# Two attention heads interleaved by pairs of time groups, x tiles 4 to 7 loaded earlier, and the first unit's values summed in four banks

### What does this kernel compute?

```python
xn = layernorm(x)                                   # x: (8, 2048, 1024)
q, k = xn @ wq, xn @ wk * 128 ** -0.5               # 8 heads of 128
v, g = xn @ wv, xn @ wg                             # 8 heads of 256
qr, kr = rotary(q), rotary(k)
qk = (qr @ kr^T) * mask                             # causal, a decay for each head
qk = qk / clip(|row sum of qk|, 1)
out = qk @ v
out = out * rsqrt(mean(out * out, axis=-1) + 1e-5)  # for each head
s = (silu(g) * out) @ wo                            # wo: (2048, 1024)
f = int8_matmul(quantise(xn), quantise(rhs))        # rhs: (1024, 1024), absmax scales
x = x + s * silu(f)
```

### What was edited?

The units' order becomes (head, group): (0,0) (0,1) (1,0) (1,1) (0,2) (0,3) (1,2) (1,3), and from head 2 on head by head as before. While heads 0 and 1 take turns, head 1's state lies in the third output bank, and the outputs of tiles 8 to 31 (units 2 to 7) use two banks in turn. The x tiles 4 to 7 are loaded ahead of the value weights of head 0; before unit 1's loop TensorE does the query and key fills of units 0 and 1 with the transposes of tiles 4 to 7 between them, then unit 0's values in four banks, first over the contraction's first half and then over its second. Tiles 8 to 15 are loaded and transposed two a unit, in units 1 to 4. The weights of heads 1 and 2 are loaded at other points; the cast of head 0's value weights is shared out in another way. In VectorE's order the second mask of a unit comes ahead of the side reduction (rhs blocks, then row extremes of x), the reduction's second part goes behind the second `ztile`, and `rope_sin` ahead of the third floor. The scale rows are made later in their units, and TensorE's wait for their copy moves to the next unit's first scores.

```diff
-NU = 32
+
+UNITS = [(h, 2 * j + k) for j in range(2) for h in range(2) for k in range(2)] + \
+    [(h, tg) for h in range(2, H) for tg in range(4)]
+NU = len(UNITS)
...
 
+def head_tile(t):
+
+    h, tg = UNITS[t // 4]
+    return h, 4 * tg + t % 4
+
+
+TILE_AT = {head_tile(t): t for t in range(4 * NU)}
+
+STATES = [t for t in range(4 * NU) if head_tile(t)[1] < NT - 1]
+STATE_AT = {t: m for m, t in enumerate(STATES)}
+
+PAIR0, PAIR1 = TILE_AT[(1, 0)], TILE_AT[(1, NT - 1)] + 1
+
+
+def out_bank(t):
+    return t % 2 if PAIR0 <= t < PAIR1 else t % 3
+
+
+def out_bank_used(t):
+
+    return max((n for n in range(t) if out_bank(n) == out_bank(t)), default=None)
+
+
+
+FILLS = [(0, 0), (0, 1), (1, 0), (1, 1)] + [(u, k) for u in range(2) for k in range(2, 6)] + \
+    [(u, k) for u in range(2, NU) for k in range(6)]
+FILL_AT = {f: n for n, f in enumerate(FILLS)}
+
+
+def slot_fills(u):
+
+    return (None, 2, 3, 4, 5, None) if u == 1 else (0, 1, 2, 3, 4, 5)
+
+
+def fill_bank(u, k):
+
+    return k - 2 if u == 0 and k >= 2 else k % 2
+
+
+def fill_before(n):
+
+    return max((m for m in range(n) if fill_bank(*FILLS[m]) == fill_bank(*FILLS[n])), default=None)
+
+
+
+X_T = {0: (4, 5, 6, 7), 1: (8, 9), 2: (10, 11), 3: (12, 13), 4: (14, 15)}
+X_N = {1: (9, 10), 2: (11, 12), 3: (13, 14), 4: (15,)}
+
+
 def rhs_block(u):
 
...
             uses.append(("k", u - 1))
-        if u < 3:
-            uses += [("x", 4 * u + 4), ("x", 4 * u + 5)]
+        uses += [("x", i) for i in X_T.get(u, ())[:2]]
         if u >= 2:
             uses.append(("z", u - 2))
-        if u < 3:
-            uses += [("x", 4 * u + 6), ("x", 4 * u + 7)]
+        uses += [("x", i) for i in X_T.get(u, ())[2:]]
         if rhs_block(u - 1) is not None:
...
-    stb = sb("stb", 2 * VW, BF16)
+    stb = sb("stb", 4 * VW, BF16)
...
+    def proj_bank(u, k):
+        n = fill_bank(u, k)
+        return ps_p[n] if n < 2 else ps_o[n - 2]
+
+    def state_bank(h):
+        return (ps_o[2] if h == 1 else ps_s)[:, 0:257]
...
-        x_loads(s, 0)
+        x_loads(s, range(4))
         s.dma_start(out=wqk_f, in_=d_wqk[0]).then_inc(s_wf[0], 16)
+        x_loads(s, range(4, 8))
         for k in range(2):
             s.dma_start(out=wvg_f[:, 2048 * k:2048 * k + 2048], in_=d_wvg[0][:, 2048 * k:2048 * k + 2048]
                         ).then_inc(s_wf[1 + k], 16)
         s.dma_start(out=cs[:, 0:1024], in_=d_cs[:, 0:1024]).then_inc(s_cs[0], 16)
-        x_loads(s, 1)
         s.dma_start(out=cols, in_=d_cols).then_inc(s_col, 16)
-        s.dma_start(out=idf, in_=d_id).then_inc(s_col, 16)
         s.dma_start(out=msk, in_=d_msk).then_inc(s_msk, 16)
+        s.dma_start(out=cs[:, 1024:2048], in_=d_cs[:, 1024:2048]).then_inc(s_cs[1], 16)
         for u in range(NU):
             p = u % 2
 
-            s.wait_ge(s_drn, 6 * u + 2)
+            s.wait_ge(s_drn, FILL_AT[(u, 1)] + 1)
             if u >= 2:
                 s.wait_ge(s_rope, u - 1)
             s.dma_start(out=sw[0:64, p, :], in_=qk[64:128, p, :]).then_inc(s_swp[p], 16)
             s.dma_start(out=sw[64:128, p, :], in_=qk[0:64, p, :]).then_inc(s_swp[p], 16)
             if u == 0:
-                s.dma_start(out=cs[:, 1024:4096], in_=d_cs[:, 1024:4096]).then_inc(s_cs[1], 16)
-                x_loads(s, 2)
+                x_loads(s, range(8, 10))
             if u == 1:
+                x_loads(s, range(10, 12))
+                s.dma_start(out=idf, in_=d_id).then_inc(s_idf, 16)
+            if u == 2:
 
                 s.wait_ge(s_cA, 2)
-                s.wait_ge(s_cD, 2)
-                x_loads(s, 3)
+                s.wait_ge(s_cD, 3)
+                x_loads(s, range(12, 14))
+                s.dma_start(out=cs[:, 2048:4096], in_=d_cs[:, 2048:4096]).then_inc(s_cs[2], 16)
+            if u == 3:
+                x_loads(s, range(14, 16))
...
+            if u == 0:
+                for i in range(4, 8):
+                    rstd(i)
+
+                g.wait_ge(s_wf[2], 16)
+                head_wqk(g, 1)
+                head_wvg(g, 1, 0)
+                head_wvg(g, 1, 1)
+                rstd(8)
             if u >= 2:
                 factor(4 * u - 5)
             if u >= 1:
                 factor(4 * u - 4)
+            if u in X_N:
+                rstd(X_N[u][0])
+            if u >= 1:
                 factor(4 * u - 3)
-            if u == 0:
-                for i in range(4, 10):
-                    rstd(i)
-            elif u < 3:
-                rstd(4 * u + 6)
+            if u in X_N and len(X_N[u]) > 1:
+                rstd(X_N[u][1])
+            if u >= 1:
                 factor(4 * u - 2)
-                rstd(4 * u + 7)
-                if u == 1:
-                    rstd(12)
-                    rstd(13)
-            if u >= 3:
-                factor(4 * u - 2)
-            if u == 1:
-                head_wqk(g, 1)
-            if u == 2:
-                head_wvg(g, 1, 0)
-                head_wvg(g, 1, 1)
-            if 4 <= u < 28 and u % 4 < 3:
+            if u == 6:
+
+                g.wait_ge(s_fill, 6 * 6)
+                head_wqk(g, 2)
+                head_wvg(g, 2, 0)
+            if u == 7:
+                head_wvg(g, 2, 1)
...
         def rope_cos(u):
-            v.wait_ge(s_drn, 6 * u + 2)
+            if u in (0, 1, 4):
+                v.wait_ge(s_cs[min(u, 2)], 16)
+            v.wait_ge(s_drn, FILL_AT[(u, 1)] + 1)
+            if u:
+
+                v.wait_ge(s_rope, u)
             step(v.tensor_tensor(t1.rearrange("p (b t) -> p b t", b=2),
                                  qk[:, u % 2, :].rearrange("p (b t) -> p b t", b=2),
                                  cs_of(u, 0), ALU.mult))
...
         v.wait_ge(s_wf[0], 16)
         v.tensor_copy(wqk[0][:, 4:8, :], wqk_f[:, 1024:2048].rearrange("p (c f) -> p c f", c=4)
                       ).then_inc(s_cD, 1)
+        stats(4)
+        stats(5)
+        normalise(4)
+        stats(6)
+        normalise(5)
+        stats(7)
+        normalise(6)
+        normalise(7)
         v.wait_ge(s_wf[1], 16)
         v.tensor_copy(wvg[0][:, 0:4, :], wvg_f[:, 0:2048].rearrange("p (c f) -> p c f", c=4)
                       ).then_inc(s_cD, 1)
-
-        stats(4)
-        stats(5)
-        normalise(4)
-        v.wait_ge(s_cs[0], 16)
+        v.wait_ge(s_wf[2], 16)
+        v.tensor_copy(wvg[0][:, 6:8, :], wvg_f[:, 3072:4096].rearrange("p (c f) -> p c f", c=2)
+                      ).then_inc(s_cD, 1)
         rope_cos(0)
-        normalise(5)
-        stats(6)
-        stats(7)
-        normalise(6)
         rope_sin(0)
-        normalise(7)
+        rope_cos(1)
         stats(8)
-        stats(9)
         normalise(8)
-        normalise(9)
-        v.wait_ge(s_col, 32)
-        v.wait_ge(s_cs[1], 16)
+        v.wait_ge(s_col, 16)
         v.wait_ge(s_msk, 16)
         for u in range(1, NU + 1):
             a = u - 1
-            i = 4 * u + 6
+            xn = X_N.get(u, ())
             mask(4 * a)
             keys(a)
             if a >= 1:
@@ -611,40 +690,34 @@
                 ztile(4 * a - 1)
             if u == NU:
                 quantise(2)
+            mask(4 * a + 1)
             side_first(u)
-            mask(4 * a + 1)
-            if u < NU:
+            if 1 < u < NU:
                 rope_cos(u)
             floor(4 * a)
-            side_second(u)
+            if xn:
+                stats(xn[0])
             if u == NU:
                 v.wait_ge(s_bD, 2)
                 ffn_drain(0)
             mask(4 * a + 2)
             ztile(4 * a)
...
-            if u < 3:
-                stats(i)
+            if xn:
+                normalise(xn[0])
             mask(4 * a + 3)
             ztile(4 * a + 1)
-            if u < 3:
-                normalise(i)
-            floor(4 * a + 2)
-            if u < 3:
-                stats(i + 1)
+            side_second(u)
+            if len(xn) > 1:
+                stats(xn[1])
             if u < NU:
                 rope_sin(u)
             if u == NU:
                 ffn_drain(1)
-            if u < 3:
-                normalise(i + 1)
-            if u == 1:
-                stats(12)
-                stats(13)
+            floor(4 * a + 2)
             ztile(4 * a + 2)
-            if u == 1:
-                normalise(12)
-                normalise(13)
+            if len(xn) > 1:
+                normalise(xn[1])
             if u == R0 + NC:
                 diagonals(0)
...
+            sl = VW * (2 * (h % 2) + i % 2)
+            s.wait_ge(s_sF, STATE_AT[t] + 1)
+            s.activation(stb[:, sl:sl + 257], state_bank(h), AF.Copy,
                          scale=float(D_H[h] ** (128.0 * (i + 1) - 1024.0))).then_inc(s_st, 1)
...
         x_tile(3)
+        for b in range(2):
+            half(0, b)
+        for i in range(4, 8):
+            x_tile(i)
+        for b in range(2):
+            half(1, b)
         s.wait_ge(s_wf[2], 16)
-        s.copy(wvg[0][:, 4:8, :], wvg_f[:, 2048:4096].rearrange("p (c f) -> p c f", c=4)
```

(245 more changed lines are left out.)

44 lines of the change are left out of this document (3 added, 41 removed).

### Where does the old version spend its time?

How to read it: one execution, slowest core, us unless ns; L and a number is a source line. 1 busy time by engine, 2 the same in 40 slices (tenths; PEclk the granted TensorE clock), 3 DMA queues, 4 the chain that set the end, 5 groups by cost and what they waited for, 6 DMA issues and landing times.

```text
span 658.0 us, 12635 instructions; the slowest of 8 cores (652.3 to 658.0 us)
## 1 busy us (share of the span) xinstructions
PE 610.9 (93%) x3520; PEld 312.1 (47%) x3520; DVE 358.1 (54%) x773; ACT 300.7 (46%) x806; POOL 196.3 (30%) x349
## 2 busy tenths in 40 slices
PE   1777899999999999999999999999999999999997
PEld 0334445444444455545555545555444444444443
DVE  6477634665655665556665666565662434343421
ACT  2535655555665564555555555555662222222210
POOL 2124423343432332333242233233322222222223
PEclk9978989999999999999999999999999999999999
DMA  8944333441343354144335243366561323232212
GB/s 233 298 154 147 59 69 81 102 109 50 82 86 77 81 120 90 49 91 104 97 81 103 68 121 81 80 150 125 86 156 41 110 91 111 82 112 81 81 49 80
DMA packets 24289, 66.83 MB, mean 102 GB/s; under 512 B 3104, under 2 KB 3360, under 8 KB 23840
## 3 DMA queue, kind: packets, MB, share of 16 engines
q1 hardware_dynamic: 18944, 50.80, 25.1%
q0 software_dynamic: 5136, 15.21, 14.2%
q10 hardware_dynamic: 144, 0.03, 0.0%
HBM read 64.45 MB, written 8.39 MB: 111 GB/s over the span
## 4 chain that ended last, share of the span: by engine, by line
PE 82%; DVE 5%; issue 4%; DMA 3%; POOL 2%; ACT 2%; SPq 1%; POOLq 0%; DVEq 0%; ACTq 0%
PE psP L878 29%; PE psO L1040 17%; PE psP L875 15%; PE psP L956 8%; PE psT L833 5%; DMA zt_r<-x_tm 3%; PE psO L915 3%; PE psS L931 2%; PE psO L911 2%; DVE sm L500 1%; PE psC L890 1%; POOL ep L351 1%; ACT xn_r L683 1%; DVE scb L440 1%; DVE bst L419 1%
## 5 line engine op out<-in xcount | busy, mean ns | idle before, releaser
L878 PE MATMUL psP<-wt_r,xn_r 128*128 128x512 bf16 x1024 | 241.6, 379 | 0.1
L878 PEld LDWEIGHTS psP<-wt_r,xn_r 128*128 128x128 bf16 x1024 | 93.8, 97 | 93.4 <-issue 0.3
L875 PE MATMUL psP<-xn_r,wt_r 128*128 128x512 bf16 x512 | 128.5, 397 | 5.0 <-ACT xn_r L683 5.0
L349 POOL TENSOR_TENSOR ep<-ep 128x1 f32<-128x1 f32 x128 | 35.7, 279 | 268.6 <-DVE ep L455 268.6
L1040 PE MATMUL psO<-xn_r,zt_r 128*128 128x512 bf16 x512 | 114.9, 379 | 0.0
L464 DVE SCALAR_TENSOR_TENSOR zs<-psO,ep,gs 128x256 bf16<-128x256 f32 x128 | 61.7, 482 | 69.0 <-POOL ep L351 68.4
L716 ACT CAST vt<-psP 128x256 bf16<-128x256 f32 x128 | 47.8, 373 | 105.5 <-PE psP L878 90.1
L351 POOL TENSOR_TENSOR ep<-ep,sm 128x1 f32<-128x1 f32 x128 | 86.3, 674 | 18.5 <-POOL ep L349 0.4
L440 DVE TENSOR_TENSOR scb<-psC,msk 128x128 bf16<-128x128 f32 x128 | 36.8, 287 | 86.8 <-PE psC L890 86.7
L875 PEld LDWEIGHTS psP<-xn_r,wt_r 128*128 128x128 bf16 x512 | 50.0, 101 | 61.0 <-issue 14.4
L399 POOL TENSOR_TENSOR wt_r<-sw_r,wt_r 128x512 f32<-128x512 f32 x32 | 40.4, 1263 | 124.6 <-DVE sw_r L670 124.6
(11 more groups left out here) (67 smaller groups left out, 638.7 us busy)
## 6 DMA issues: line engine op xcount, KB each, us to landing
zt_r<-x_tm SPq DMA_DIRECT2D x16, 512.0 KB, 9.6
sw_r<-qk_r SPq DMA_DIRECT2D x64, 128.0 KB, 2.3
xs<-x_tm SPq DMA_DIRECT2D x16, 512.0 KB, 3.5
wt_r<-x_tm SPq DMA_DIRECT2D x16, 512.0 KB, 3.7
out<-wt_r SPq DMA_DIRECT2D x32, 256.0 KB, 2.1
wt_r<-wvg POOLq DMA_DIRECT2D x14, 512.0 KB, 5.3
xs<-rhsT SPq DMA_DIRECT2D x8, 512.0 KB, 3.5
xn_r<-wo POOLq DMA_DIRECT2D x4, 1024.0 KB, 10.3
```

The source lines that it names most:

```text
L875: ins = t.matmul(b[:, 0:512], wqk[h % 2][:, c, 128 * k:128 * k + 128], xnT[:, tg, c, :], start=(c == 0), stop=(c == NC - 1))
L878: ins = t.matmul(b[:, 0:512], xnT[:, tg, c, 128 * (k - 2):128 * (k - 2) + 128], wvg[h % 2][:, c, :], start=(c == 0), stop=(c == NC - 1))
```

### What were the times without the change?

| what | before |
| --- | --- |
| time, median of 3 runs | 659.53 us (658.89 to 659.54) |
| profiled execution, its own time | 659.88 us |
| profiled execution, span of the slowest core | 658.0 us (cores 652.3 to 658.0) |
| TensorE busy (PE, matmuls) | 610.9 us, 93% |
| TensorE weight loads (PEld, overlapping) | 312.1 us, 47% |
| VectorE (DVE) / ScalarE (ACT) / GpSimd (POOL) busy | 358.1 / 300.7 / 196.3 us |
| chain that ended last, share by engine | PE 82%, DVE 5%, issue 4%, DMA 3%, POOL 2%, ACT 2% |

### What was predicted before the run?

The prediction took TensorE, busy for 93% of the span, to set the end. Its terms, 11 (start) + 2 (masks) - 3 (output banks) - 2.5 (late weights), gave 7.5 us faster: 652 us, range 645 to 658.

### What happened to the run time?

Change in run time: -1.4%.

| what | before | after |
| --- | --- | --- |
| time, median | 659.41 us (4 runs, 658.89 to 659.54) | 649.88 us (4 runs, 648.71 to 651.01) |
| ratio after / before | | 0.9857 (95% interval 0.9838 to 0.9876) |
| span of the slowest core in the profiled execution | 658.0 us | 648.5 us (cores 640.2 to 648.5) |
| TensorE matmuls busy | 610.9 us, 93% | 599.8 us, 92% |
| VectorE / ScalarE / GpSimd busy | 358.1 / 300.7 / 196.3 us | 356.7 / 297.5 / 169.4 us |

The change is 9.5 us faster.

The account below looks back on a forecast made before the run.

Parts of the forecast that it names:

- The start: Up to unit 4: tiles 4 to 7 land before the value weights; unit 4 starts at 85.5 instead of 97.8, about 11 us.
- Unit 1's remaining values: In the start, after both units' queries and keys and unit 0's values: they start at 48 us and end at 58.5.
- units 2 and 3 take 12.7 us each plus two tiles' transposes: In the start: units 2 and 3 need no new x and take the steady unit's 12.7 us each plus two tiles' transposes.
- The order: In VectorE's units: masking before the side reduction may return 2 of the 6.4 us that outputs wait for masks.
- nearly all the idle time lies in the first 100 us: TensorE over the whole span: busy for 93% of it, with nearly all its idle time in the first 100 us.
- two output banks: Units 2 to 7: each output waits for the tile two before; where the rhs reduction delays that tile, 3 us lost in all.
- late weights: Head 2's last value weights, asked for at unit 7's end, take 5.3 us, landing about 2.5 us after their first matmul.

### Why the prediction came out near the total, with two of its terms wrong

**The main cause of the measured 9.5 us is VectorE's order within a unit (the second mask ahead of the side reduction, the reduction's second part behind the second gated tile, the third floor behind the rotary's second half), which the prediction put at 2 us.** With that order alone in the kernel before, the time went from 659.75 to 650.72 us (one execution). With the old order put back into the changed kernel, everything else of the change gave 1.8 us (657.95 us, ratio 0.9973, 0.9962 to 0.9983). The forecast of 652 us lay near the measured 649.88 by luck in the sizes: an oversized start and an undersized order offset each other.

**The start: forecast 11 us, measured about 3.** It is 3.2 us as the median of the cores, and 5.1 between the slowest cores of the two kernels (unit 5 begins at 105.22 us where it began at 110.28). The early steps held. Unit 1's remaining values were forecast for 48 us and started at 47.73; they were to end at 58.5, and unit 2 began at 56.69. The step that failed is "units 2 and 3 take 12.7 us each plus two tiles' transposes": I had taken some 0.8 us for the two tiles. Unit 2 took 17.4 us (to 74.07), and units 3 and 4 took 15.57 and 15.58 us, where a unit without x tiles took 12.47 in the kernel before (97.81 to 110.28 us), so a unit with two tiles takes at least 3.1 us more. TensorE shows 1.7 us of that at one place:

```profile
84.99 0.61 PE L912 MATMUL psT<-idb,stg 128*128 128x128 bf16 x8
87.31 0.61 PE L912 MATMUL psT<-idb,zs 128*128 128x128 bf16 x8 [1.71 <-ACT xn_r L756]
```

There is one transpose bank; the z transposes (of gated tiles, for the output projection) wait until ScalarE has emptied it of the x tile, and ScalarE has a value drain, a state copy and the squares to do first:

```profile
84.97 0.37 ACT L789 CAST vt<-psP 128x256 bf16<-128x256 f32 x1 [0.70 <-PE psP L937]
85.24 0.39 ACT L790 ACTIVATE gs<-psP 128x256 bf16<-128x256 f32 x1
85.51 0.40 ACT L811 ACTIVATE stb<-psO 128x257 bf16<-128x257 f32 x1
85.78 0.41 ACT L801 ACTIVATE sqj<-psO 128x256 bf16<-128x256 f32 x1
...
86.13 1.04 ACT L756 COPY xn_r<-psT 128x1024 bf16<-128x1024 bf16 x1
```

With the z transposes put ahead of the second x tile in units 2 and 3, two of three such waits went, and the kernel took 647.44 us (ratio to the kernel before 0.9808, where the change has 0.9857). The kernel before had no unit with x tiles behind unit 2; the change has them in units 1 to 4, so it moved a part of their cost and did not remove it.

**The order: forecast 2 us, measured 16 in the units and 5 of it given back.** The order alone made the 8 units with a rhs block 8.6 us shorter in sum (114.6 to 106.0) and the 16 with row extremes of x 7.5 (212.0 to 204.5); it lost 5 us in the last units and 2 in the old start (108.9 to 110.9). The prediction began from "nearly all the idle time lies in the first 100 us". Of TensorE's 47.1 us of idle time before, 30.1 lie there; 17 lie behind. I sized the term from the listed wait of outputs for masks, 6.4 us in all, and took a third of it. That sum undercounts: in a unit with a rhs block it lists 0.64 us once, while the unit gets 1.2 us shorter, since the gap between the two matmuls is 0.92 us (187.52 to 188.44) where it is 0.10 without a wait, and later outputs of the unit start late by amounts too short to be listed. I also thought of the mask's move only. Moving the second mask alone in the kernel before gave 2 us (658.43 against 660.43 us): the third mask then waits behind the reduction's second part, which takes 0.75 + 0.69 us. The moves work together: with the second mask alone put back, the changed kernel took 659.83 us, ratio 0.9994 (0.9981 to 1.0006), and kept nothing of its gain.

**The cost of two output banks and of late weights: forecast 3 + 2.5 us, measured about 5.9.** With the new order, the units with a rhs block take 106.0 us in sum without the interleaved heads and 111.9 with them (113.4 on the slowest core). Both mechanisms held: on every core the outputs wait 3.6 us for gated tiles while two banks take turns, and one fill waits 1.3 to 3.0 us for head 2's late weights. A third term was not forecast. On three of the cores, which waited 2.2, 2.2 and 3.0 us for the weights, TensorE's granted clock then fell to half of full speed, its level of 1.2 GHz, for 3.4, 3.4 and 6.8 us, and these units took 113.4 to 115.4 us in sum; on the other five it stayed at full, and they took 111.3 to 111.5. The slowest core is one of the three. That asking earlier would mend the weights' part did not hold when tried: with the second half of head 2's value weights asked for one unit earlier, right behind the first, the kernel took 651.68 us (ratio 0.9865, 0.9839 to 0.989), no less than the change.

**Not forecast: 5 us lost in the last units, and about 2 gained from the scale rows.** From the first mask of unit 28's tiles to the output projection the change takes 62.4 us instead of 57.4, the order alone 62.6, and the changed kernel with the old order 58.2: most of the loss comes with the order. It isn't the mask's place, as the kernel before with the second mask alone moved takes 57.3. It lies at two places. The first is from the first mask of unit 28's tiles to that of unit 29's, 15.1 us instead of 13.2 (13.9 with the old order put back). The chain of the changed kernel there:

```profile
425.88 6.81 DMA sw_r<-qk_r
...
434.19 0.23 DVE ep L528
...
435.18 0.55 POOL ep L414
...
438.37 0.69 DVE kts L517
```

The output weights are being loaded, and the swap (the copy that exchanges the rotary's halves) takes 6.8 us. It took 5.4 to 6.1 us there in the kernel before too, where the third floor (L528, the first step towards a tile's normalising factor) stood ahead of the operation that waits for the swap. It now stands behind that operation, `rope_sin`, so the floor, GpSimd's factor, the gated tile, eight small operations for the row scales (436.23 to 438.06 us) and then the next mask and keys (438.37 us) all wait for the swap.

The second place is the last unit's tiles, 22.1 us to the output projection instead of 19.4 (19.0 with the old order put back). No rotary and no side reduction runs there; of the three moves only the floor's changes anything, which now stands behind a drain of the quantised product (L647):

```profile
474.38 0.06 DVE qk_r L647
...
474.99 0.23 DVE ep L528
...
476.73 0.81 DVE xs L636
477.64 0.70 DVE stg L640
...
478.59 0.61 PE psT L912 x8
```

The floor's way through GpSimd and back (the gated tile waits 1.13 us for it) now delays the gated tile and the quantised tile behind it (L636, L640), and TensorE waits 2.4 us for it instead of 1.1. On six of the eight cores the granted clock then stands at half for 3.4 us, and this part takes 21.8 to 22.1 us; on the two where it stays at full there it takes 20.4 and 20.5. The floor's place wasn't tried by itself.

The scale rows' move removes two waits of 0.9 us for their copy; the units with row extremes are 2.3 us shorter with it (204.5 against 202.2).

### What carries over to other kernels?

Look in the steady units, not only where the busy digits are low: 0.6 us listed once in a unit was worth 1.2 us in each of eight, and the order as a whole more than the start, where 30 us were idle. In the order of an engine that serves TensorE, put ahead what TensorE asks for next, and look at what the moved work then stands ahead of; one move alone only handed the wait on. Where something in the order waits for a late transfer or for another engine's product, put nothing behind it that the next unit needs. And look at the granted clock behind a wait of TensorE: a wait of 2.4 us that was 1.3 us longer than before was followed on six cores by a stretch at half clock, and the work behind it took 1.4 to 1.7 us longer there than on the two other cores.

### What did the runs show of the hardware that I had not expected?

TensorE's granted clock can fall in the midst of a kernel that is otherwise full of matmuls. In the kernel before, and in the changed kernel with the old order, it stays at full on every core from the end of the start to the last few us; in the changed kernel it falls to half for 3.4 to 6.8 us on seven of eight cores, once or twice. The waits of 2.2 to 3.0 us for weights and of 2.4 us in the last unit stand ahead of most of these stretches. The wait alone does not decide it: two cores had the 2.4 us wait and kept the full clock behind it.

A small transfer within the chip's memory slows down much beside weight loads. The swap of the rotary's halves, two copies of 128 KB, takes 2.6 us as the median of the changed kernel (before 2.3); it took 5.9 us where head 2's weights are being loaded, 6.8 us beside the output weights, and 10.9 us with three weight loads at once. These are the changed kernel's DMA issues between 130 and 150 us (KB each, median us from issue to landing):

```profile
wt_r<-wvg POOLq DMA_DIRECT2D x2, 512.0 KB, 7.8
wt_r<-wqk POOLq DMA_DIRECT2D x1, 512.0 KB, 7.1
xs<-rhsT SPq DMA_DIRECT2D x1, 512.0 KB, 6.5
sw_r<-qk_r SPq DMA_DIRECT2D x2, 128.0 KB, 5.9
```

The load of rhs on SyncE's own queue isn't the reason: one unit earlier the same load follows the swap, without weight loads, and the swap takes 2.2 to 2.4 us.

The Trainium skill (DMA: Bandwidth & Descriptors, section "Queues, rings and completion order") says that each DMA engine goes round its queues packet by packet. The same page of the Trainium skill, section "Issuing engines are not separate DMA queues", says that transfers issued by ScalarE, SyncE or GpSimd run on the same 16 DMA engines and interleave. The trace agrees as far as it goes: the swap is SyncE's, the weight loads are GpSimd's, and they slow each other (the value weights take 7.8 us here and 5.7 as the median of the kernel).
